# Decoder layer: two elementwise steps of VectorE computed by POOL

### What does this kernel compute?

```python
def reference(x, ctx_512, Wq, bq, Wk, bk, Wv, bv, Wo, bo, w_gate, w_up, w_down):
    x = _layernorm(x + linear_attention(x))       # phi(q) * cumsum(phi(k) * v), 16 heads of 32
    x = _layernorm(x + cross_attention(x, ctx, ctx))  # 32 query heads of 16, 8 key heads, softmax
    x = _layernorm(x + ffn(x))   # h_bitlinear(silu(gate) * up): Hadamard, 8-bit activations, ternary weights
    return x

def cross_attention(q, k, v):
    scores = jnp.einsum('bkgsd,bktd->bkgst', qh, kh) / scale
    weights = jax.nn.softmax(scores, axis=-1)
    out = jnp.einsum('bkgst,bktd->bkgsd', weights, vh)
```

### Which lines change?

`x_q2` moves from VectorE to POOL. The addition at the end of `s_out` becomes a POOL step of its own, `s_res`. VectorE now waits, before it overwrites `att`, until POOL has read it for the previous half. The lists of TensorE, ScalarE and the DMA queue are unchanged, and that of VectorE loses the `x_q2` steps. POOL's list gets three steps per batch.

```diff
 "dve":  (one batch)
-    ... s_out.1@1 c_qd.1@0 c_dn.0@0 d_ln@1 x_q2@2 c_norm.0@0 c_dn.1@0 d_norm@1 ...
+    ... s_out.1@1 c_qd.1@0 c_dn.0@0 d_ln@1 c_norm.0@0 c_dn.1@0 d_norm@1 ...
 "pool":  (the start and one batch)
-    x_prep@0 s_copy@0 t_lower.0.0@0 t_lower.0.2@0 x_o.1@0 x_prep@1 t_lower.1.0@0 t_lower.1.2@0 t_lower.2.0@0 x_o.1@1
-    t_lower.2.2@0 s_copy@1 x_prep@2 d_ln@0 x_o.1@2 s_copy@2 x_prep@3 c_dn.0@0 d_ln@1 c_dn.1@0 x_o.1@3 s_copy@3
+    x_prep@0 s_copy@0 t_lower.0.0@0 t_lower.0.2@0 x_o.1@0 x_q2@0 x_prep@1 t_lower.1.0@0 t_lower.1.2@0 t_lower.2.0@0
+    s_res.0@0 x_o.1@1 t_lower.2.2@0 s_copy@1 x_prep@2 s_res.1@0 x_q2@1 d_ln@0 x_o.1@2 s_res.0@1 s_copy@2 x_prep@3
+    s_res.1@1 c_dn.0@0 x_q2@2 d_ln@1 c_dn.1@0 x_o.1@3 s_res.0@2 s_copy@3 x_prep@4 s_res.1@2 c_dn.0@1 x_q2@3 d_ln@2
 class Vector:
-                def x_q2(self, n):
-                    after(dve, q1_made, n)
-                    nc.vector.tensor_tensor(qp[2], qres, qp[1], ALU.subtract).then_inc(q2_made.sem, 1)
-
...
                     nc.vector.reciprocal(rden[:, :, :], o[:, :, :, HD]).then_inc(norm_step[h].sem, 1)
                     after(dve, norm_step[h], n, 1)
+                    after(dve, r2_made, n - 1 + h, 1 if h else 2)
                     nc.vector.tensor_tensor(att[:, :, :].rearrange("p t (h d) -> p t h d", h=NH // 2), o[:, :, :, 0:HD],
                                             rden[:, :, :].rearrange("p t (h o) -> p t h o", o=1)
                                             .broadcast_to([P, LT, NH // 2, HD]), ALU.mult).then_inc(norm_step[h].sem, 1)
-                    after(dve, norm_step[h], n, 2)
-                    nc.vector.tensor_tensor(r2[:, :, 256 * h:256 * h + 256], att[:, :, :],
-                                            y1[:, n % 2, :, 256 * h:256 * h + 256], ALU.add).then_inc(r2_made.sem, 1)
 class Pool:
+                def x_q2(self, n):
+                    after(pool, q1_made, n)
+                    nc.gpsimd.tensor_tensor(qp[2], qres, qp[1], ALU.subtract).then_inc(q2_made.sem, 1)
+
+                def s_res(self, n, h):
+                    after(pool, norm_step[h], n, 2)
+                    if h == 0:
+                        after(pool, y2_made, n - 1)
+                    nc.gpsimd.tensor_tensor(r2[:, :, 256 * h:256 * h + 256], att[:, :, :],
+                                            y1[:, n % 2, :, 256 * h:256 * h + 256], ALU.add).then_inc(r2_made.sem, 1)
```

More of the change, by code:

```diff
@@ L412, in decoder_layer @@
             "dve": """t_abs.0@0 x_k.1@0 t_sum.0@0 x_v.1@0 t_lower.0.1@0 x_c@0 t_quarter.0.0@0 t_quarter.0.1@0 x_q.3@0 t_lower.0.3@0
-                x_ctx@0 t_quarter.0.2@0 t_quarter.0.3@0 x_o.1@0 x_norm@0 x_split@0 x_q2@0 t_abs.1@0 t_sum.1@0 t_lower.1.1@0
-                s_max.0@0 s_max.1@0 s_max.2@0 s_max.3@0 s_max.4@0 t_quarter.1.0@0 t_quarter.1.1@0 x_k.1@1 t_lower.1.3@0 x_v.1@1
-                s_max.5@0 s_max.6@0 s_max.7@0 t_quarter.1.2@0 t_quarter.1.3@0 s_mT.0@0 s_max.8@0 x_c@1 s_max.9@0 s_max.10@0
@@ L416, in decoder_layer @@
[L416 to L464, removed]
@@ L465, in decoder_layer @@
-                s_out.0@9 c_qd.0@8 x_norm@10 c_H.1.1@8 x_split@10 s_out.1@9 c_qd.1@8 c_dn.0@8 d_ln@9 x_q2@10 c_norm.0@8 c_dn.1@8
-                d_norm@9 c_norm.1@8 d_had@9 x_k.1@11 s_max.0@10 x_v.1@11 s_max.1@10 s_max.2@10 s_max.3@10 s_max.4@10 d_hx@9
-                s_max.5@10 s_max.6@10 s_max.7@10 d_diag@9 d_qx@9 s_max.8@10 s_mT.0@10 x_c@11 x_q.3@11 c_gate.0@9 x_ctx@11
-                s_max.9@10 c_gate.1@9 c_up.0@9 s_max.10@10 c_up.1@9 s_max.11@10 c_gate.2@9 c_gate.3@9 c_up.2@9 c_up.3@9
-                c_fly.0.0@9 s_max.12@10 s_max.13@10 s_max.14@10 s_max.15@10 c_fly.0.1@9 s_mT.1@10 c_fly.0.2@9 c_fly.1.0@9
@@ L470, in decoder_layer @@
-                c_fly.0.3@9 c_fly.1.1@9 x_o.1@11 c_fly.1.2@9 c_H.0.1@9 c_fly.1.3@9 s_out.0@10 c_qd.0@9 x_norm@11 c_H.1.1@9
-                x_split@11 s_out.1@10 c_qd.1@9 c_dn.0@9 d_ln@10 x_q2@11 c_norm.0@9 c_dn.1@9 d_norm@10 c_norm.1@9 d_had@10
-                x_k.1@12 s_max.0@11 x_v.1@12 s_max.1@11 s_max.2@11 s_max.3@11 s_max.4@11 d_hx@10 s_max.5@11 s_max.6@11
+                x_ctx@0 t_quarter.0.2@0 t_quarter.0.3@0 x_o.1@0 x_norm@0 x_split@0 t_abs.1@0 t_sum.1@0 t_lower.1.1@0 s_max.0@0
+                s_max.1@0 s_max.2@0 s_max.3@0 s_max.4@0 t_quarter.1.0@0 t_quarter.1.1@0 x_k.1@1 t_lower.1.3@0 x_v.1@1 s_max.5@0
@@ new lines, in decoder_layer @@
+                s_max.6@0 s_max.7@0 t_quarter.1.2@0 t_quarter.1.3@0 s_mT.0@0 s_max.8@0 x_c@1 s_max.9@0 s_max.10@0 x_q.3@1
+                s_max.11@0 x_ctx@1 s_max.12@0 s_max.13@0 s_max.14@0 s_max.15@0 t_abs.2@0 s_mT.1@0 t_sum.2@0 x_o.1@1 s_out.0@0
+                t_lower.2.1@0 t_quarter.2.0@0 t_quarter.2.1@0 x_norm@1 t_lower.2.3@0 t_quarter.2.2@0 x_split@1 t_quarter.2.3@0
+                s_out.1@0 d_ln@0 d_norm@0 d_had@0 x_k.1@2 x_v.1@2 s_max.0@1 s_max.1@1 s_max.2@1 s_max.3@1 s_max.4@1 d_hx@0
@@ new lines, in decoder_layer @@
+                s_max.5@1 s_max.6@1 s_max.7@1 d_diag@0 d_qx@0 s_max.8@1 s_mT.0@1 x_c@2 x_q.3@2 c_gate.0@0 x_ctx@2 s_max.9@1
+                c_gate.1@0 c_up.0@0 s_max.10@1 c_up.1@0 s_max.11@1 c_gate.2@0 c_gate.3@0 c_up.2@0 c_up.3@0 c_fly.0.0@0
+                s_max.12@1 s_max.13@1 s_max.14@1 s_max.15@1 c_fly.0.1@0 s_mT.1@1 c_fly.0.2@0 c_fly.1.0@0 c_fly.0.3@0 c_fly.1.1@0
+                x_o.1@2 c_fly.1.2@0 c_H.0.1@0 c_fly.1.3@0 s_out.0@1 c_qd.0@0 x_norm@2 c_H.1.1@0 x_split@2 s_out.1@1 c_qd.1@0
@@ new lines, in decoder_layer @@
+                c_dn.0@0 d_ln@1 c_norm.0@0 c_dn.1@0 d_norm@1 c_norm.1@0 d_had@1 x_k.1@3 s_max.0@2 x_v.1@3 s_max.1@2 s_max.2@2
+                s_max.3@2 s_max.4@2 d_hx@1 s_max.5@2 s_max.6@2 s_max.7@2 d_diag@1 d_qx@1 s_max.8@2 s_mT.0@2 x_c@3 x_q.3@3
+                c_gate.0@1 x_ctx@3 s_max.9@2 c_gate.1@1 c_up.0@1 s_max.10@2 c_up.1@1 s_max.11@2 c_gate.2@1 c_gate.3@1 c_up.2@1
+                c_up.3@1 c_fly.0.0@1 s_max.12@2 s_max.13@2 s_max.14@2 s_max.15@2 c_fly.0.1@1 s_mT.1@2 c_fly.0.2@1 c_fly.1.0@1
@@ new lines, in decoder_layer @@
+                c_fly.0.3@1 c_fly.1.1@1 x_o.1@3 c_fly.1.2@1 c_H.0.1@1 c_fly.1.3@1 s_out.0@2 c_qd.0@1 x_norm@3 c_H.1.1@1
+                x_split@3 s_out.1@2 c_qd.1@1 c_dn.0@1 d_ln@2 c_norm.0@1 c_dn.1@1 d_norm@2 c_norm.1@1 d_had@2 x_k.1@4 s_max.0@3
+                x_v.1@4 s_max.1@3 s_max.2@3 s_max.3@3 s_max.4@3 d_hx@2 s_max.5@3 s_max.6@3 s_max.7@3 d_diag@2 d_qx@2 s_max.8@3
+                s_mT.0@3 x_c@4 x_q.3@4 c_gate.0@2 x_ctx@4 s_max.9@3 c_gate.1@2 c_up.0@2 s_max.10@3 c_up.1@2 s_max.11@3
+                c_gate.2@2 c_gate.3@2 c_up.2@2 c_up.3@2 c_fly.0.0@2 s_max.12@3 s_max.13@3 s_max.14@3 s_max.15@3 c_fly.0.1@2
@@ new lines, in decoder_layer @@
+                s_mT.1@3 c_fly.0.2@2 c_fly.1.0@2 c_fly.0.3@2 c_fly.1.1@2 x_o.1@4 c_fly.1.2@2 c_H.0.1@2 c_fly.1.3@2 s_out.0@3
+                c_qd.0@2 x_norm@4 c_H.1.1@2 x_split@4 s_out.1@3 c_qd.1@2 c_dn.0@2 d_ln@3 c_norm.0@2 c_dn.1@2 d_norm@3 c_norm.1@2
+                d_had@3 x_k.1@5 s_max.0@4 x_v.1@5 s_max.1@4 s_max.2@4 s_max.3@4 s_max.4@4 d_hx@3 s_max.5@4 s_max.6@4 s_max.7@4
+                d_diag@3 d_qx@3 s_max.8@4 s_mT.0@4 x_c@5 x_q.3@5 c_gate.0@3 x_ctx@5 s_max.9@4 c_gate.1@3 c_up.0@3 s_max.10@4
@@ new lines, in decoder_layer @@
+                c_up.1@3 s_max.11@4 c_gate.2@3 c_gate.3@3 c_up.2@3 c_up.3@3 c_fly.0.0@3 s_max.12@4 s_max.13@4 s_max.14@4
+                s_max.15@4 c_fly.0.1@3 s_mT.1@4 c_fly.0.2@3 c_fly.1.0@3 c_fly.0.3@3 c_fly.1.1@3 x_o.1@5 c_fly.1.2@3 c_H.0.1@3
+                c_fly.1.3@3 s_out.0@4 c_qd.0@3 x_norm@5 c_H.1.1@3 x_split@5 s_out.1@4 c_qd.1@3 c_dn.0@3 d_ln@4 c_norm.0@3
+                c_dn.1@3 d_norm@4 c_norm.1@3 d_had@4 x_k.1@6 s_max.0@5 x_v.1@6 s_max.1@5 s_max.2@5 s_max.3@5 s_max.4@5 d_hx@4
+                s_max.5@5 s_max.6@5 s_max.7@5 d_diag@4 d_qx@4 s_max.8@5 s_mT.0@5 x_c@6 x_q.3@6 c_gate.0@4 x_ctx@6 s_max.9@5
@@ new lines, in decoder_layer @@
+                c_gate.1@4 c_up.0@4 s_max.10@5 c_up.1@4 s_max.11@5 c_gate.2@4 c_gate.3@4 c_up.2@4 c_up.3@4 c_fly.0.0@4
+                s_max.12@5 s_max.13@5 s_max.14@5 s_max.15@5 c_fly.0.1@4 s_mT.1@5 c_fly.0.2@4 c_fly.1.0@4 c_fly.0.3@4 c_fly.1.1@4
+                x_o.1@6 c_fly.1.2@4 c_H.0.1@4 c_fly.1.3@4 s_out.0@5 c_qd.0@4 x_norm@6 c_H.1.1@4 x_split@6 s_out.1@5 c_qd.1@4
+                c_dn.0@4 d_ln@5 c_norm.0@4 c_dn.1@4 d_norm@5 c_norm.1@4 d_had@5 x_k.1@7 s_max.0@6 x_v.1@7 s_max.1@6 s_max.2@6
@@ new lines, in decoder_layer @@
+                s_max.3@6 s_max.4@6 d_hx@5 s_max.5@6 s_max.6@6 s_max.7@6 d_diag@5 d_qx@5 s_max.8@6 s_mT.0@6 x_c@7 x_q.3@7
+                c_gate.0@5 x_ctx@7 s_max.9@6 c_gate.1@5 c_up.0@5 s_max.10@6 c_up.1@5 s_max.11@6 c_gate.2@5 c_gate.3@5 c_up.2@5
+                c_up.3@5 c_fly.0.0@5 s_max.12@6 s_max.13@6 s_max.14@6 s_max.15@6 c_fly.0.1@5 s_mT.1@6 c_fly.0.2@5 c_fly.1.0@5
+                c_fly.0.3@5 c_fly.1.1@5 x_o.1@7 c_fly.1.2@5 c_H.0.1@5 c_fly.1.3@5 s_out.0@6 c_qd.0@5 x_norm@7 c_H.1.1@5
+                x_split@7 s_out.1@6 c_qd.1@5 c_dn.0@5 d_ln@6 c_norm.0@5 c_dn.1@5 d_norm@6 c_norm.1@5 d_had@6 x_k.1@8 s_max.0@7
```

(60 more changed lines are left out.)

31 lines of the change are left out of this document (30 added, 1 removed).

### What does the profiler show before the change?

How to read it: one execution, slowest core, us unless ns; L and a number is a source line. 1 busy time by engine, 2 the same in 40 slices (tenths; PEclk the granted TensorE clock), 3 DMA queues, 4 the chain that set the end, 5 groups by cost and what they waited for, 6 DMA issues and landing times.

```text
span 1654.4 us, 27958 instructions
## 1 busy us (share of the span) xinstructions
PE 1532.2 (93%) x11366; PEld 1110.5 (67%) x11366; DVE 1438.5 (87%) x1775; ACT 854.0 (52%) x924; POOL 209.9 (13%) x154
## 2 busy tenths in 40 slices
...
DMA packets 100132, 75.88 MB, mean 46 GB/s; under 512 B 6044, under 2 KB 85148, under 8 KB 99496
## 3 DMA queue, kind: packets, MB, share of 16 engines
...
...
## 4 chain that ended last, share of the span: by engine, by line
PE 79%; DVE 9%; ACT 4%; issue 4%; DMA 2%; SPq 1%; POOL 1%; POOLq 0%; DVEq 0%; ACTq 0%
PE psum L826 17%; PE psum L957 14%; PE psum L976 7%; PE psum L867 7%; PE psum L888 7%; PE psum L846 6%; PE psum L994 6%; PE psum L901 5%; PE psum L930 2%; ACT attn_mem L1028 2%; PE psum L912 1%; DVE ffn_mem L1414 1%; DMA ffn_mem<-in_L_ffn_w_gate 1%; PE psum L986 1%; PE psum L824 1%
## 5 line engine op out<-in xcount | busy, mean ns | idle before, releaser
L1307 DVE TENSOR_REDUCE mneg<-psum 128x4 f32<-128x1024 f32 x256 | 302.0, 1218 | 23.8 <-PE psum L867 21.4
L1028 ACT ACTIVATE attn_mem<-psum 128x1024 f32<-128x1024 f32 x256 | 254.0, 1035 | 71.9 <-PE psum L901 69.5
L1025 ACT ACTIVATE ffn_mem<-psum 128x1024 f32<-128x1024 f32 (+1 forms) x112 | 104.6, 936 | 240.4 <-PE psum L922 131.4
L901 PE MATMUL psum<-attn_mem,kst 98*128 98x512 bf16 x512 | 143.5, 382 | 13.8 <-ACT attn_mem L1028 7.5
L867 PE MATMUL psum<-kst,attn_mem 96*128 96x256 bf16 x1024 | 144.1, 278 | 11.4 <-DVE mneg L1307 3.4
L1414 DVE TENSOR_TENSOR ffn_mem<-ffn_mem 128x1024 f32<-128x1024 f32 x128 | 150.3, 1213 | 0.6
L888 PE MATMUL psum<-attn_mem,vpad 128*32 128x256 f32 x2048 | 138.8, 389 | 1.8 <-ACT attn_mem L1028 0.6
L976 PE MATMUL psum<-had,ffn_mem 128*128 128x128 f32 x1024 | 123.6, 280 | 17.6 <-DVE ffn_mem L1414 17.4
L976 PEld LDWEIGHTS psum<-had,ffn_mem 128*128 128x128 f32 x1024 | 120.5, 195 | 26.1 <-issue 24.0
L994 PE MATMUL psum<-downT,qdT 128*128 128x512 fp8e4 x512 | 123.4, 397 | 12.6 <-ACT qdT L1025 12.6
L1455 POOL TENSOR_TENSOR rstd<-vare,neg_half 128x2 f32<-128x2 f32 x16 | 23.9, 1493 | 866.1 <-DVE vare L1201 866.0
...
## 6 DMA issues: line engine op xcount, KB each, us to landing
...
```

The costliest lines, as they stand in the source:

```text
L901: last = mm(region(v, n)[:, h * L:(h + 2) * L], kst[0:KM, g, t * P:(t + 1) * P], qst[0:KM, GQ * g + h:GQ * g + h + 2, :], start=True, stop ...
L1025: return nc.scalar.activation(dst, src, ACT.Copy)
L1028: return nc.scalar.activation(dst, src, ACT.Exp, **kw)
L1307: nc.vector.tensor_reduce(mneg[:, h, t, GQ * g:GQ * (g + 1)], region(f"max{u}", n).rearrange("p (h t) -> p h t", h=GQ), AX_X, ALU.max, neg ...
```

### What were the times without the change?

| | before |
|---|---|
| median of 3 runs | 1655.21 us (1655.12 to 1656.26) |
| the profiled execution's own time | 1656.21 us |
| its span in the profile | 1654.4 us |
| TensorE matmul busy | 1532.2 us (93%) |
| VectorE busy | 1438.5 us (87%) |
| ScalarE busy | 854.0 us (52%) |
| POOL busy | 209.9 us (13%) |

### Did it help?

Run time stayed within half a per cent, up by 0.23%.

| | before | after |
|---|---|---|
| median of 22 runs each | 1655.58 us | 1659.55 us (1652.55 to 1664.00) |
| ratio to before | | 1.0023, 95% interval 1.0012 to 1.0033 |
| profiled execution, its span | 1656.21 us, 1654.4 us | 1655.36 us, 1653.5 us |

The changed kernel is slower by 0.23%, 4 us. Its executions gather in two groups, from 1652 to 1656 us (8 of 22) and from 1658 to 1664 us (14); the profile after is of the first kind, and the first experiment brought one of the second.

A forecast was written before the change was run, and what follows sets the result against it. TensorE was taken to bound the middle batches, which bring 0 us; a start stall of 1 to 2 us against 1.2 us and twice 0.6 us won was summed as -2 to +2 us, giving 1655.5 us, range 1650 to 1663.

The forecast's parts named there:

- Middle batches bring nothing, as TensorE sets the pace.: Middle batches: TensorE busy 91.54 of 92.30 us, so 2.6 us off VectorE only lengthens its wait; 0 us.
- POOL takes about 1.4 us for a residual and 2.7 us for the query part: POOL's moved steps, every batch: some 5.5 us on an engine busy 10.98 of 92.30 us; no stall expected in middle batches.
- In the first batches the queries of the second batch come some 7 us late: First batches: POOL's longer work may stall TensorE by 1 to 2 us, against about 1.2 us won ahead of weights' sums.
- The strongest way to the slower side: Roundings beside residuals on POOL: TensorE waits 0.7 us in each of 14 batches, giving 1665 us; slower overall had chance 0.31.
- The drained end wins 0.6 us twice.: Drained end, where residuals lie on the chain: moving them to POOL wins 0.6 us twice.

The follow-up runs named there:

- the first experiment: The changed kernel timed once more with no edit, on the same chip as the next three runs: 1664.36 us, ratio 1.0047 to the kernel before.

### Why was the prediction right in its range and wrong in its sum?

The main cause of the slower time is the place of one step in POOL's list: the second batch's third query part (`x_q2`) stood behind the key preparation of the third batch (`x_prep`), which waits for a load. With that preparation put behind it, and behind the two steps next to it (the second residual and the inverse root of the first batch), the kernel took 1651.46 us, ratio 0.9982 (0.9972 to 0.9991), where the change took 1659.55, ratio 1.0023 (1.0012 to 1.0033), and 1664.36, ratio 1.0047 (1.0032 to 1.0062), when it was timed again beside that run. With the residual and the root moved ahead and the query part alone kept late it took 1661.52 us, ratio 1.0040 (1.0027 to 1.0054); with the query part alone moved ahead 1653.43 us, ratio 0.9995 (0.9983 to 1.0007).

That the time lies in the predicted range, 1650 to 1663 us, is in part luck. Two terms of the sum were mis-sized and partly cancel, the terms as they stand (a stall of 1 to 2 us against 1.2 us and twice 0.6 us won) add up to a gain of 0.4 to 1.4 us and not to between -2 and +2, and when timed again the same kernel took 1664.36 us, outside the range. The terms one by one:

- *Middle batches bring nothing, as TensorE sets the pace.* Right. In the period from 800 to 892.3 us TensorE is busy for 91.49 us, before for 91.54; a batch takes 92.2 us before and after. But the 2.6 us taken from VectorE did not all go into its wait for TensorE: the wait grew by 0.4 us (3.08 to 3.47), the two pairs of roundings by 1.2 us, and a small step of the layer norm's statistics by 1.2 us (0.17 to 1.33).
- *POOL takes about 1.4 us for a residual and 2.7 us for the query part, and the third part of a middle batch comes 0 to 1 us later.* The sizes are near: a residual took 1.27 us undisturbed and 1.64 us on average, the query part 2.13 us. Counted from the batch's residual sum of the linear attention, the third part of the middle batch was ready after 27.95 us (824.03 - 796.08), before after 28.44 (823.62 - 795.18). So it came no later, and TensorE waited for no queries there. The key preparation stands ahead of the query part in the middle batches too, but there it ended at 818.94 us, 3 us before the query part began.
- *In the first batches the queries of the second batch come some 7 us late, which stalls TensorE by 1 to 2 us, against 1.2 us won.* This is the step that failed. A delay was foreseen: the third part was ready at 176.83 us before, and at 179.54 and 184.07 us in the two profiles taken of the changed kernel, 2.7 and 7.2 us later. Its price was not. The DMA queue starts none of the twelve stacks before the third part is written, so all of them came that much later; TensorE waited 2.4 us for them in one profile and 4.3 us in the other, and in both the twenty products after the wait took 4.45 us in place of 2.61, at a granted clock of 0.50, the lower level of 1.2 GHz. From the second batch to the third the loss was 4.5 and 8.5 us. What the start won was mis-sized too: the second batch began 2.7 to 2.9 us earlier, not 1.2, because with the first batch's query part VectorE was also rid of a wait of 1.12 us for that part's input, ahead of the weights' sums; with the query part alone on POOL the second batch began 2.2 us earlier, with the residuals alone it did not. The sum of the two is a loss of 1.6 and 5.8 us at the third batch, where the prediction had about zero.
- *The strongest way to the slower side is POOL holding VectorE's roundings back in every batch.* It does hold them back (1.29 us became 0.68 and 1.48 us, 1.78 became 2.09), but TensorE doesn't wait for them. With only the residuals on POOL, the kernel took 1655.47 us, ratio 1.0001 (0.9990 to 1.0013).
- *The drained end wins 0.6 us twice.* This was wrong, though small. A residual lay on the chain in two places. In the first, the stretch from the start of the instruction ahead of it (`work<-psum,work`) to the start of the next rounding took 4.32 us in place of 4.65, 0.3 won. In the second, the stretch from the start of the last scaling ahead of it (`ds<-ds,wscale`) to the end of the roundings took 3.69 us in place of 3.22, 0.5 lost, since the two roundings beside POOL's addition took 2.30 us in place of 1.38. In the whole drained end such sizes are hidden: two kernels with the same lists for this stretch, the change and the one with the key preparation last, differ there by 5.4 us (1660.9 - 1446.19 = 214.7 and 1647.6 - 1438.27 = 209.3), at different granted clocks.

The two profiles of the changed kernel also show how an execution becomes one of the slower kind; that all of them do so in this way is not shown. At 164.4 us of the earlier profile eight products of TensorE took 1.06 us, and its clock fell behind them; in the later one it had fallen before, and the eight took 1.94 us. TensorE had waited 3.6 and 3.8 us before them. The context copy on POOL, which begins the chain to the queries, so started at 167.67 and at 169.05 us. In the later profile that was just behind a VectorE instruction with two inputs in SBUF (`ffn_mem`, `act_f`), and the copy took 3.00 us:

```profile
169.00 2.33 DVE L1251 SCALAR_TENSOR_TENSOR qdT<-ffn_mem,wthr,act_f 128x2048 bf16<-128x2048 f32 x1
```

It ended at 172.05 us, 0.72 us after that instruction. In the earlier profile it started before that instruction and took 0.85 us. All eight profiles of this case show the same: in four the copy starts 0.05 us behind the instruction and takes 3.00 us, in four it starts ahead of it and takes 0.85 or 0.86 us. The Trainium skill, page "SBUF — State Buffer", section "Who interferes with whom", says that the two engines share one pair of ports under an exclusive lock, that a VectorE instruction with two SBUF inputs contends with a GpSimd instruction that reads SBUF, and that the order of issue decides which of them is blocked. The eight profiles agree (POOL is GpSimd).

The query part by itself on POOL took 1656.44 us, ratio 1.0010 (0.9998 to 1.0022), though TensorE waits 4.5 us for the queries in its trace. At the sixteenth batch's residual sum this profile is 4.8 us behind the kernel before, nearly as far as the changed kernel's later one (5.3 us); its drained end is 4 us shorter than that of the kernel before. Why the drained end differs so, and whether the residuals on POOL lengthen it, stays open.
